# Making half of a state-space stage inside the attention batches of a fused block

## The edit

For the first half of the state-space layer, the concat product (seven of the eight tiles), the first norm, the parameters, the values and the first 32 steps of the recurrence are issued inside the attention batches 3 to 15, one piece at a time in the side bank. The arena's memory map is laid out anew so that these tiles and attention's live side by side. The second half's norm and parameters move into the first group. The recurrence is scaled so that its diagonal is one: a step is one product and one sum, in place of two products and a sum, and the scale (`growth`, from a running product `prod` of 1 + dt*kd over time) is put on the norm rows by a new VectorE instruction. In a group, the norm's sums `ss` are issued ahead of the kernel products, and the mask ahead of the determinant; sums of all groups go to rows of one tile.

```diff
-CONST_AT = (11, 10)
+CONST_AT = (5, 10)
+CAT_AT = ((3, 3), (5, 3), (7, 3), (9, 3), (14, 4), (15, 1), (15, 3))
+LN_AT = ((10, 3), (10, 9), (11, 3), (11, 9))
+VAL_AT = ((12, 9), (13, 9), (14, 0), (14, 2), (14, 6), (14, 8), (14, 10), (14, 12))
+PARAM_AT, DT_AT, DAMP_AT, SPREAD_AT, SILU_AT = (12, 3), (13, 3), (13, 4), ((14, 12), (15, 0)), (15, 2)
...
-                    sp.wait_ge(s_rc, G + 1)
+                    sp.wait_ge(s_rcs, G + 1)
                     sp.dma_start(rows16, rc).then_inc(s_rout, 16)
...
+                    if (b, kt) in CAT_AT:
+                        cat(CAT_AT.index((b, kt)))
+                    if (b, kt) in LN_AT:
+                        ln_turn(LN_AT.index((b, kt)))
+                    if (b, kt) == PARAM_AT:
+                        params(0)
+                    if (b, kt) == DT_AT:
+                        dt_turn(0)
+                    if (b, kt) in VAL_AT:
+                        value_early(VAL_AT.index((b, kt)))
+                    if (b, kt) in SPREAD_AT:
+                        for m in range(2):
+                            spread(0, 2 * SPREAD_AT.index((b, kt)) + m)
+            cat(7)
...
                 for g in range(NG):
                     u = later_spread(hf, g)
+                    if hf == 0 and g == 0:
+                        bc(0, 0)
+                        for m in range(4):
+                            spread(1, m)
+                        bc(0, 1)
+                        pe.wait_ge(s_bcc, 8)
+                        layer_norm(3)
+                        bc(0, 2)
+                        params(1)
+                        bc(0, 3)
+                        pe.wait_ge(ln_sems[3][5], 4)
+                        values(0)
+                        ss(0)
+                        continue
                     bc(g, 0)
+                    values(g)
                     if g > 1:
                         outputs(g - 2)
-                    values(g)
-                    bc(g, 1)
...
                     bc(g, 2)
+                    bc(g, 3)
+                    ss(g)
...
                         kernels(g - 1)
-                    ss(g)
...
+                    if (b, kt) == SILU_AT:
+                        for v in range(VC):
+                            silu_early(v)
+                        nc.scalar.preload_act_table_set("natural_log_exp_and_others")
...
+            def conv_early(v):
+
+                dve.wait_ge(s_cm, v + 1)
+                o, src = val[:, v, :], ps[:, SIDE, :]
+                for k in (2, 1, 0):
+                    s = (3 - k) * HB
+                    ins = V.scalar_tensor_tensor(o[:, s:HT], src[:, 0:HT - s], conv_w[:, v, k:k + 1], o[:, s:HT], ALU.mult, ALU.add)
...
             def recur(u, t0, n):
 
-                w, sk = psi[u // 2 % NPASS], skew[u // 2 % NPASS]
-                dve.wait_ge(s_bcc, 6 * u + 6)
+                w = psi[u // 2 % NPASS]
+                dve.wait_ge(s_bcc, 4 * u + 4)
                 for k in range(t0, t0 + n):
-                    t, r = TH * (u % 2) + k, 3 * (TH * u + k)
-                    q, p_ = w[:, 0, t, :].rearrange("p (r s) -> p r s", r=2), w[:, 1, t, :].rearrange("p (r s) -> p r s", r=2)
-                    V.tensor_tensor(rm.rearrange("p j (r s) -> p j r s", r=2), p_.unsqueeze(1).to_broadcast([P, 2, 2, NS]),
-                                    coef[:, 0:2, k, :].unsqueeze(2).to_broadcast([P, 2, 2, NS]), ALU.mult).then_inc(s_rec, 1)
-                    V.tensor_tensor(w[:, 1, t + 1, :].rearrange("p (r s) -> p r s", r=2), q,
-                                    coef[:, 2, k, :].unsqueeze(1).to_broadcast([P, 2, NS]), ALU.mult).then_inc(s_rec, 1)
-                    dve.wait_ge(s_rec, r + 2)
-                    V.tensor_tensor(w[:, :, t + 1, :], rm, sk[:, :, t, :], ALU.add).then_inc(s_rec, 1)
-                    dve.wait_ge(s_rec, r + 3)
+                    t, r = TH * (u % 2) + k, 2 * (TH * u + k)
+                    V.tensor_tensor(rm.rearrange("p j (r s) -> p j r s", r=2), w[:, :, t, :].rearrange("p j (r s) -> p j r s", r=2),
+                                    coef[:, :, k, :].unsqueeze(2).to_broadcast([P, 2, 2, NS]), ALU.mult).then_inc(s_rec, 1)
+                    dve.wait_ge(s_rec, r + 1)
+                    V.tensor_tensor(w[:, :, t + 1, :], w[:, :, t, :], rm[:, ::-1, :], ALU.add).then_inc(s_rec, 1)
+                    dve.wait_ge(s_rec, r + 2)
...
+                    if (b, kt) == (B - 1, 1):
+                        start(0)
+                    if b == B - 1 and kt >= 2:
+                        recur(0, 3 * (kt - 2), 3 if kt < KT - 1 else 2)
...
+                def scaled(g):
+
+                    G = NG * hf + g
+                    dve.wait_ge(s_rc, G + 1)
+                    dve.wait_ge(s_grow, hf + 1)
+                    V.tensor_tensor(rc, rc, growth[:, hf, :], ALU.mult).then_inc(s_rcs, 1)
...
                 determinant(0)
+                scaled(0)
                 for g in range(NG):
                     vectors(g)
+                    if hf == 0 and g == 0:
+                        for part in range(12):
+                            params(1, part)
+                        dve.wait_ge(s_grow, 2)
+                    if hf == 0 and g == 1:
+                        dve.wait_ge(s_dtc, 2)
                     chunk(g)
+                    if g + 1 < NG:
+                        scaled(g + 1)
+                    masked(g)
                     if g + 1 < NG:
                         determinant(g + 1)
                     if g > 0:
                         outputs(g - 1)
-                    masked(g)
```

More of the change, by code:

```diff
@@ L187, in build, with param_rows @@
         d = carve(2 * HT).rearrange("p (j t) -> p j t", j=2)
+        assert cursor[0] <= wp_at
+        cursor[0] = wp_at
+        dtt = carve(256).rearrange("p (b h) -> p b h", b=4)
+        ut = [carve(512).rearrange("p (b i) -> p b i", b=4) for _ in range(2)]
+        assert cursor[0] <= late_at
+        cursor[0] = late_at
+        t2 = carve(2 * HT).rearrange("p (j t) -> p j t", j=2)
+        pd = carve(2 * HT, F16).rearrange("p (f j t) -> p f j t", f=2, j=2)
+        coef = carve(2 * TH * NS).rearrange("p (j t s) -> p j t s", j=2, t=TH)
+        growth = carve(2 * HT).rearrange("p (f t) -> p f t", f=2)
+        rc = carve(HT)
         xn_b = t2
         gtmp = bt
-        cursor[0] = 0
+        def param_rows(a):
+            rows = arena[:, a:a + 4 * HT].rearrange("p (j t) -> p j t", j=4)
+            return rows, arena[:, a + 4 * HT:a + 5 * HT + HB]
+        cp, prod = zip(param_rows(val_at + 3 * HT - HB), param_rows(psi1_at + 4 * HT))
+        cursor[0] = xb_at
         xn_c = carve(2 * D).rearrange("p (u d) -> p u d", u=2)
@@ L584, in pv, with cat @@
                 last.then_inc(s_pv, 1)
+            def cat(t):
+                if t == 0:
+                    weights_there(pe, 1)
+                side_free(pe, ("cat", t))
+                pe.wait_ge(s_oh, 2 * t + 2)
+                pe.wait_ge(s_ol, 2 * t + 2)
+                w_hi, w_lo = (w[:, 1, :].rearrange("p (c n) -> p c n", c=DC) for w in (wh, wl))
+                k = 0
+                for a, b in ((oth, w_hi), (oth, w_lo), (otl, w_hi)):
+                    for c in range(DC):
+                        last = mm(bank(SIDE), a[:, c, t * P:(t + 1) * P], b[:, c, :], start=(k == 0), stop=(k == 3 * DC - 1))
+                        k += 1
+                last.then_inc(s_y, 1)
@@ new lines, in ln_turn, with wide @@
+            def ln_turn(i):
+                pe.wait_ge(ln_sems[2][2], i + 1)
+                side_free(pe, ("ln", i))
+                for c in range(DC):
+                    last = nc.tensor.transpose(bank(SIDE)[:, c * P:(c + 1) * P], xn_b[:, i % 2, c * P:(c + 1) * P], ident[:, :])
+                last.then_inc(ln_sems[2][3], 1)
+            def wide(half, n, v, dst, done):
+                s = chunk_at(half, n + v // 4)
+                if v % 4 == 0:
+                    weights_there(pe, s)
+                hi = wh[:, slot(s), :].rearrange("p (c n) -> p c n", c=DC)
+                lo = wl[:, slot(s), :].rearrange("p (c n) -> p c n", c=DC)
+                cols = slice((v % 4) * P, (v % 4 + 1) * P)
+                k = 0
+                for a, b in ((hi, xbh), (hi, xbl), (lo, xbh)):
+                    for c in range(DC):
+                        last = mm(dst, a[:, c, cols], b[:, c, :], start=(k == 0), stop=(k == 3 * DC - 1))
+                        k += 1
+                last.then_inc(done, 1)
@@ new lines, in value_early, with params @@
+            def value_early(v):
+                if v == 0:
+                    pe.wait_ge(ln_sems[2][4], 4)
+                    pe.wait_ge(ln_sems[2][5], 4)
+                side_free(pe, ("val", v))
+                wide(0, 0, v, bank(SIDE), s_vp)
+            def params(hf):
+                pe.wait_ge(ln_sems[2 + hf][4], 4)
+                pe.wait_ge(ln_sems[2 + hf][5], 4)
+                pe.wait_ge(s_cact, 2)
+                pe.wait_ge(s_cdve, 3)
+                if hf == 0:
```

(174 more changed lines are left out.)

347 lines of the change are left out of this document (173 added, 174 removed).

## The program it belongs to

```python
# attention: 16 heads of 32; one key and value head for all; keys are 2 x 1601, the context twice
x = x + attention(layernorm(x), ctx, w_q, w_kv) @ w_concat

# state-space layer: 1024 inner channels, 32 heads of 32, 32 states
h = layernorm(x)
proj = h @ W_in.T                          # gate 1024, value 1024, params 64
value = silu(conv4(proj.value) + dw_bias)  # causal, 4 taps over time
dt = clip(softplus(params0 + dt_bias), 1e-4, 0.1);  kd = 0.5 * sigmoid(params1);  A = exp(A_log)
bc = (value @ W_bc.T).reshape(..., 32, 4, 32);  bc = bc / (norm(bc) + 1e-8)
Bz, Bx, Cz, Cx = bc                        # u is value, split into heads
for t in range(64):                        # per head and state
    S = 1 / (1 + dt*kd + dt*dt*A)
    z = S * (z - dt*A*s + dt*Bz*u)
    s = s + dt*z + dt*Bx*u
    y = Cz.z + Cx.s
x = x + ((y + skip*value) * silu(gate)) @ W_out.T

x = x + routed_low_rank(layernorm(x))
```

## Baseline

| | |
|---|---|
| median of the timed executions | 1547.27 us (1544.38 to 1549.37) |
| the profiled execution, its span | 1546.79 us, 1545.1 us |
| TensorE matmul busy | 1331.5 us, 86% |
| VectorE busy | 1034.6 us, 67% |
| ScalarE busy | 623.9 us, 40% |
| chain that ended last, by engine | PE 59%, DVE 26%, ACT 6%, DMA 5% |

### Its profile

One profiled execution on the slowest core, in us unless ns is written; L12 is line 12 of the kernel. 1 busy time (PEld: TensorE's weight loads), 2 busy tenths in 40 slices (PEclk: granted clock), 3 DMA queues, 4 the chain that ended last, 5 costly groups with the idle time before them and its releaser, 6 DMA issues.

```text
span 1545.1 us, 27408 instructions
## 1 busy us (share of the span) xinstructions
PE 1331.5 (86%) x11490; PEld 622.5 (40%) x11490; DVE 1034.6 (67%) x1895; ACT 623.9 (40%) x1090; POOL 222.7 (14%) x166
## 2 busy tenths in 40 slices
PE   4799999999999999747869999875988898996678
PEld 3233444443444433323335444442334444553343
DVE  7776667777677764578887787786616869443642
ACT  5255555555555555345232333323333233231220
POOL 5575554554200000000000000000000000000000
PEclk9799999999999999878969989987998899997889
DMA  7778565555533000001304333320223333332201
GB/s 273 291 267 310 200 222 213 204 195 195 181 127 143 2 1 1 28 1 55 116 28 124 90 103 103 90 90 28 82 99 93 104 99 107 118 97 57 79 12 48
DMA packets 52059, 180.56 MB, mean 117 GB/s; under 512 B 6432, under 2 KB 6816, under 8 KB 49888
## 3 DMA queue, kind: packets, MB, share of 16 engines
q1 hardware_dynamic: 50928, 178.58, 33.6%
q10 hardware_dynamic: 1008, 0.23, 0.1%
HBM read 147.32 MB, written 31.46 MB: 116 GB/s over the span
## 4 chain that ended last, share of the span: by engine, by line
PE 59%; DVE 26%; ACT 6%; DMA 5%; issue 3%; SPq 1%; DVEq 0%; ACTq 0%
PE ps L581 12%; PE ps L741 10%; PE ps L521 6%; PE ps L568 6%; PE ps L552 5%; DMA arena<-norm_rows 3%; DVE arena L1475 3%; DVE arena L1470 3%; PE ps L780 3%; PE ps L870 3%; PE ps L664 3%; DVE arena L1472 2%; DVE arena L1292 1%; DMA norm_rows<-arena 1%; PE ps L934 1%
## 5 line engine op out<-in xcount | busy, mean ns | idle before, releaser
L1322 DVE TENSOR_REDUCE arena<-ps 128x1 f32<-128x802 f32 x256 | 248.4, 989 | 144.4 <-PE ps L552 142.9
L1039 ACT ACTIVATE arena<-ps 128x512 f32<-128x512 f32 (+1 forms) x416 | 228.5, 596 | 164.5 <-PE ps L568 162.5
L741 PE MATMUL ps<-arena,wh 128*128 128x512 f16 x1024 | 251.1, 402 | 10.5 <-ACT arena L1116 10.5
L741 PEld LDWEIGHTS ps<-arena,wh 128*128 128x128 f16 x1024 | 102.4, 103 | 157.5 <-issue 44.7
L568 PE MATMUL ps<-arena 104*128 104x512 f16 (+1 forms) x416 | 157.2, 390 | 0.3 <-ACT arena L1039 0.3
L581 PE MATMUL ps<-arena 128*32 128x256 f32 (+1 forms) x1664 | 135.1, 397 | 3.9 <-DVE arena L1341 3.9
L552 PE MATMUL ps<-arena 96*128 96x401 f16 x512 | 133.3, 344 | 5.7 <-issue 2.9
L581 PE MATMUL ps<-arena,ones 128*32 128x256 f32 (+1 forms) x1664 | 130.5, 386 | 0.0
L741 PE MATMUL ps<-arena,wl 128*128 128x512 f16 x512 | 120.9, 379 | 0.0
L1572 DVE TENSOR_TENSOR wst<-wst,arena 128x2048 f32<-128x2048 f32 x16 | 36.7, 2292 | 117.1 <-DMA arena<-norm_rows 117.1
L461 POOL TENSOR_TENSOR wl<-wst,wh 128x1024 f16<-128x1024 f32 x50 | 107.3, 2146 | 4.2
(11 more groups left out here) (221 smaller groups left out, 1762.2 us busy)
## 6 DMA issues: line engine op xcount, KB each, us to landing
arena<-in_ctx SPq DMA_DIRECT2D x16, 3202.0 KB, 12.0
wst<-in_w SPq DMA_DIRECT2D x52, 512.0 KB, 6.9
wh<-w SPq DMA_DIRECT2D x46, 512.0 KB, 3.6
wl<-w SPq DMA_DIRECT2D x46, 512.0 KB, 4.5
arena<-norm_rows SPq DMA_DIRECT2D x64, 256.0 KB, 4.9
w<-wh SPq DMA_DIRECT2D x48, 256.0 KB, 4.3
w<-wl SPq DMA_DIRECT2D x48, 256.0 KB, 5.6
norm_rows<-arena SPq DMA_DIRECT2D x16, 256.0 KB, 2.0
```

Source lines behind the costliest of these rows:

```text
L741: last = mm(bank(j), a[:, c, j % 2, :], b[:, c, :], start=(k == 0), stop=(k == 3 * VC - 1))
L1039: f(pr[k % 2][0:nk, 512 * q:512 * q + 512], ps[0:nk, n % 2, :], ACT.Exp, scale=SC).then_inc(s_exp, 1)
L1322: V.tensor_reduce(mxp[:, n // 2, n % 2:n % 2 + 1], ps[:, o:o + 2, 0:KB], AX.XY, ALU.max).then_inc(s_itemfree, 1)
```

## Forecast, written ahead of the run

It took attention to be bound by TensorE and the stage behind by a serial chain: 197 to 75 + 63 + 10 = 148 us, about 50 less; groups 30 less. 1547 - 50 - 30 = 1467 us, between 1430 and 1510.

## Measured

Run time went up by 3.6%.

The changed kernel takes 1604.0 us (1597.01 to 1606.25, four executions), against 1547.97 us before (four executions): a ratio of 1.0358, 95% interval 1.0321 to 1.0395. It is slower by 56 us. The forecast was 1467 us.

A forecast was written before the change was run, and what follows sets the result against it.

The forecast's parts named there:

- Attention is bound by TensorE, so what is put there adds its TensorE time, about 50 us.: In attention: TensorE busy all 97 us; seven concat tiles, eight value tiles, norm, parameters and spreads add about 50 us.
- Stalls cost another 25 us, so attention ends 75 us later.: In attention: ScalarE's silus and table change, and VectorE's convolution ahead of the maxima, stall TensorE 25 us; end 75 later.
- The serial stage behind attention lasts 197 us.: Behind attention: from concat products at 622.7 us to the first group's norm multiply, put at 819.6 us, 197 us.
- 63 us forecast: Left behind attention: last concat tile 10, second norm 20, 32 recurrence steps 21, determinant and row trip 12 us.
- The other half's parameters cost about 10 us in the first group.: In the first group: the second half's parameters, now on VectorE there, cost about 10 us more.
- 2 us less in each of sixteen groups, 30 us.: In the sixteen groups: shorter recurrence, earlier norm sums and mask, less new row scaling, save 2 us each, 30 us.
- the recurrence step took 0.65 us as forecast: In the recurrence: a step loses its 218 ns product, keeps two of 292 ns; with waits 0.65 us.
- The way to end slower that the prediction named: In attention: some 50 waiting pieces stall TensorE 3 us each, another 125 us, about 1592 us; slower had chance 0.07.

## Review

### Why the prediction was wrong

The kernel became 56 us slower, 1604.0 us, where 1467 us had been forecast. The main cause: VectorE's pieces that empty the one side bank of PSUM had been written behind the maxima of their key tile, and TensorE, in its own written order, stood before the next use of that bank. Attention grew by 159 us, and all that stands behind it became only 103 us shorter. With only VectorE's order turned, and all work kept, the kernel took 1551.6 us: 52 of the 56 us are gone.

The mechanism is a ring. A maximum on VectorE waits for TensorE's scores; what empties the bank waits behind the maximum; the next product into the bank waits for that; and all scores behind this product, for which the next maxima and exponentials wait, stand still with it. While such a wait lasts, VectorE runs dry in its turn: in batches 10 to 15 the maxima waited 39 us for scores in the kernel before, 78 in the changed one and 46 with the order turned. The Trainium skill says in "PSUM — Partial Sum Buffer", section "Engine vs sequencer instructions", that the queues of ScalarE, VectorE and GpSimd are strict first in, first out, and that matmuls start in program order. The trace agrees: a value tile waited 2.05 us for a convolution of 2.26 us that began only after a maximum of 0.99 us, though its own input was ready 1.8 us before the maximum began and VectorE stood idle for 0.89 of them.

The steps of the prediction, one by one:

- **Attention is bound by TensorE, so what is put there adds its TensorE time, about 50 us.** That the added products cost their own time was right: with one of twelve products left in each piece, the kernel took 1566.1 us (one execution), 38 us less, as 176 products of 217 ns make. But it is the smaller part of the growth.
- **Stalls cost another 25 us, so attention ends 75 us later.** This is the step that failed. Attention ended 159.4 us later, 782.2 us against 622.8. From batch 3 on TensorE's idle time grew by 76 us and its busy time by 85. The 25 us were a guess without a row behind it. A TensorE busy for 97 of 97 us means that a wait anywhere in its stream is lost time; the prediction used it only to price work, and not to ask for each new piece who must be done before the next use of its bank. It named the convolution as standing ahead of the maxima, as a load on them; what cost the time was the maxima that stood ahead of the convolution, and putting the pieces that empty the bank first took 52 us off.
- **The clock was left out.** In batches 10 to 14 the granted clock fell from 0.98 to 0.87. With the order turned, the same 1667 matmuls were busy 17 us less at 0.94. So the waits were paid twice: as idle time, and in products at the lower of the two levels, 1.2 and not 2.4 GHz.
- **The serial stage behind attention lasts 197 us.** A row was misread: the norm multiply at 819.6 us is the second group's. The first group's is at 782.9, so the stage lasted 160 us and there were 37 us less to win. What would be left of it was well placed: 63 us forecast, 69 measured.
- **The other half's parameters cost about 10 us in the first group.** The step to the second group grew by 21.9 us. ScalarE's damping stood in front of the second group's copy of the values and waited for VectorE's parameters, and TensorE waited 39.2 us for the copy. With these four instructions moved behind the copy the step fell by 12.5 us, and the kernel took 1589.1 us; the other 9.4 us were not taken apart.
- **2 us less in each of sixteen groups, 30 us.** The size held: 32.9 us from the second to the sixteenth group and 1.2 behind, and the recurrence step took 0.65 us as forecast. How it divides between the shorter recurrence and the new order within a group was not tried.

The misses add up: attention 84, the misread row 37, the stage 6, the first group 12, the groups 4 the other way, 135 us in all; 1467 and 135 make 1602. The way to end slower that the prediction named, inserted pieces that wait and hold up maxima and probabilities in the engines' written order, is of the kind that came; it had been given a chance of 0.07. That its 1592 us, from 3 us for each of some 50 pieces, lies near the 1604 is luck in part: it let attention grow by 200 us, where it grew by 159, and it kept the misread row.

Left open: with the order turned and the tiles copied out of the bank at once, the kernel took 1548.3 us, level with before (0.9998, 0.9972 to 1.0024), and attention still ended at 721.6 us. From batch 3 on TensorE was busy 63 us more there than before and idle 40 us more; the 231 matmuls that the trace shows more make about 50 us at 217 ns each, an estimate. In the last batch TensorE was idle for 15 to 20 us of 44 to 49 in the changed kernel and in each variant whose attention was altered, against 2 of 24 before; in the changed kernel's last 11 us of attention the chain runs through the recurrence steps that stand in front of the last batch's division on VectorE. That was read from the trace and not tried.

### What to carry to other kernels

When work is put into a phase that one engine fills, price the waits as well as the work: for each inserted piece, find what must be done before its buffer's next use, and what stands in front of that in the other engine's order. Instructions that free a shared buffer go ahead of those that wait for the saturated engine; here that order alone was worth 52 us of 1604. Before a stage is summed from a row of a repeated instruction, check which repetition it is.

### What the runs showed of the hardware

With short waits TensorE's clock was lower in a phase in which it was otherwise busy: after a wait of 2.05 us the first eight products of a value tile took 2.73 us and the last four 1.91 (granted clock 0.53 from 716.7 to 720.0 us), against 1.90 and 1.03 us where, with VectorE's order turned, the wait was 0.17 (granted clock 1.00 from 660.0 to 668.6 us). Batches 10 to 14 had a clock of 0.87 in the changed kernel, of 0.89 with the same waits but 38 us fewer products, and of 0.94 with VectorE's order turned and all products there. With the tiles copied out of the bank too and the products left out it was 0.92. In these runs the clock went with the gaps more than with the amount of work.
